# The identity matrix made on GpSimd instead of loaded, and one more idle product behind each of the first two fronts

## The diff under test

SyncE no longer loads the identity. GpSimd writes zeros over it and then, with an affine selection, puts 1.0 where row and column agree; TensorE waits for that instead. Behind each of the first two fronts TensorE runs two products on `hid0` instead of one.

```diff
@@ sync
             load_piece(0)
-            sp.dma_start(ident[:], ident_in).then_inc(S["ident_loaded"], 16)
             load_piece(1)
             load_projection(K)
@@ tensor
             pe.wait_ge(S["idle_ready"], 1)
             keep_clock(6, width=PW)
-            pe.wait_ge(S["ident_loaded"], 16)
+            pe.wait_ge(S["ident_made"], 2)
             front(0)
-            keep_clock(1, width=PW)
+            keep_clock(2, width=PW)
             front(1)
-            keep_clock(1, width=PW)
+            keep_clock(2, width=PW)
             pe.wait_ge(S["idle_ready"], 2)
@@ gpsimd
+            pool.memset(ident[:], 0.0).then_inc(S["ident_made"], 1)
+            pool.wait_ge(S["ident_made"], 1)
+            pool.affine_select(ident[:], ident[:], [[1, P]], ALU.not_equal, 1.0, base=0, channel_multiplier=-1) \
+                .then_inc(S["ident_made"], 1)
             for e in range(E):
                 pool.memset(iota[:, e:e + 1], float(e)).then_inc(S["r_consts"], 1)
```

More of the change, by code:

```diff
@@ L234, in update_piece @@
             return U - UA if U < UB else U - UB if U < UC else U - UC if U < UD else U - UD
-        names = ("ident_loaded consts late_consts wk_raw wq_raw wv_raw wc_raw w1_raw w2_raw sel_raw out_stored "
+        names = ("ident_made consts late_consts wk_raw wq_raw wv_raw wc_raw w1_raw w2_raw sel_raw out_stored "
                  "idle_ready half_ready wa_hi wa_lo "
```

## The program it belongs to

```python
x = x + _layernorm(_L0_attn_ref(_layernorm(x), L0_attn_W, L0_attn_b))      # qkv projection, column norms
x = x + _layernorm(_L0_ffn_ref(_layernorm(x), gate, up, down in 4-bit codes with scales))
x = x + _layernorm(_L1_attn_ref(_layernorm(x), Wq, Wk, Wv, Wu, Wo))        # linear attention, 16 heads
x = x + _layernorm(_L1_ffn_ref(_layernorm(x), gate_w, w1, b1, w2, b2))     # 8 experts, top 2
```

## Baseline

| | before |
|---|---|
| time, median of 3 (us) | 273.15 (273.05 to 273.42) |
| profiled execution, its own time (us) | 272.7 |
| its span, slowest core (us) | 270.9 (core 3) |
| spans of cores 0 to 7 (us) | 270.1, 270.4, 270.8, 270.9, 268.8, 269.6, 269.6, 270.1 |
| mean granted TensorE clock, cores 0 to 7 | 0.994, 0.988, 0.985, 0.988, 0.994, 0.992, 0.993, 0.991 |
| busy on core 3: PE, VectorE, ScalarE, GpSimd | 93%, 67%, 45%, 36% |

### One profiled run, no edit

The page is one execution under the profiler, slowest core; times in us unless marked ns, Lnnn a source line. Parts: engine busy times, 40 slices in busy tenths (PEclk is TensorE's granted clock), DMA queues, the critical chain, the costliest instruction groups (busy, mean ns, idle before and its releaser), DMA issues.

```text
span 270.9 us, 4039 instructions; the slowest of 8 cores (268.8 to 270.9 us)
## 1 busy us (share of the span) xinstructions
PE 252.1 (93%) x1437; PEld 212.7 (79%) x1437; DVE 180.8 (67%) x404; ACT 122.1 (45%) x214; POOL 97.6 (36%) x134
## 2 busy tenths in 40 slices
PE   7799897999999999999979999999999797999990
PEld 5688457888888888888868888898788366988990
DVE  2799976988989864427884533379744876563654
ACT  1498832465455434232512427453345521563412
POOL 2158456776776850006670005304200344100002
PEclk9799999999999999999999999999999999999997
DMA  5944300233230023000000084000000000000002
GB/s 126 253 148 120 116 0 2 60 107 97 87 92 27 2 64 129 2 0 0 2 0 0 1 269 175 1 2 0 0 0 2 0 0 1 2 0 2 0 0 79
DMA packets 8467, 13.36 MB, mean 49 GB/s; under 512 B 1376, under 2 KB 7536, under 8 KB 8192
## 3 DMA queue, kind: packets, MB, share of 16 engines
q1 hardware_dynamic: 8448, 13.11, 16.4%
HBM read 12.58 MB, written 0.52 MB: 48 GB/s over the span
## 4 chain that ended last, share of the span: by engine, by line
PE 76%; DVE 10%; issue 4%; ACT 4%; POOL 2%; DMA 2%; SPq 0%; DVEq 0%; POOLq 0%; ACTq 0%
PE ps L336 23%; PE ps L338 22%; PE ps L337 22%; PE ps L352 3%; PE ps L346 2%; DMA x<-x_in 2%; DVE xn L901 2%; DVE xl L909 1%; PE ps L597 1%; ACT qT L739 1%; PE ps L491 1%; DVE ps L986 1%; POOL frstd L1324 1%; ACT xh L671 1%; DVE hsum L1168 1%
## 5 line engine op out<-in xcount | busy, mean ns | idle before, releaser
L336 PE MATMUL ps<-xl,wfh 128*128 128x512 f32 (+1 forms) x136 | 52.6, 387 | 2.9 <-DVE hid L1059 1.5
L338 PE MATMUL ps<-xh,wfl 128*128 128x512 f32 (+1 forms) x136 | 52.0, 382 | 0.0
L337 PE MATMUL ps<-xh,wfh 128*128 128x512 f32 (+1 forms) x136 | 51.7, 380 | 0.0
L758 ACT ACTIVATE hh<-hid 128x512 fp32r<-128x512 f32 x32 | 20.2, 632 | 49.3 <-DVE hid L1059 49.3
L1065 DVE TENSOR_TENSOR hl<-hid,hh 128x512 fp32r<-128x512 f32 x32 | 29.6, 926 | 15.5 <-ACT hh L758 15.5
L336 PE MATMUL ps<-wfl,hh 128*128 128x256 f32 x128 | 36.2, 283 | 0.0
L337 PE MATMUL ps<-wfh,hh 128*128 128x256 f32 x128 | 36.2, 283 | 0.0
L338 PE MATMUL ps<-wfh,hl 128*128 128x256 f32 x128 | 36.2, 283 | 0.0
L1379 POOL TENSOR_TENSOR weight<-code,sc 128x384 f32<-128x384 fp8e4 x32 | 32.2, 1027 | 8.9 <-DVE code L961 8.9
L1059 DVE TENSOR_TENSOR hid<-hid,ps 128x512 f32<-128x512 f32 x32 | 21.7, 677 | 20.0 <-PE ps L338 12.7
L336 PEld LDWEIGHTS ps<-xl,wfh 128*128 128x128 f32 x136 | 25.6, 189 | 7.5 <-DVE hid L1059 1.7
(11 more groups left out here) (188 smaller groups left out, 551.6 us busy)
## 6 DMA issues: line engine op xcount, KB each, us to landing
pk<-packed SPq DMA_DIRECT2D x16, 192.0 KB, 2.4
sc<-scales SPq DMA_DIRECT2D x16, 192.0 KB
w1raw<-w SPq DMA_DIRECT2D x1, 1408.0 KB, 8.1
w2raw<-w SPq DMA_DIRECT2D x1, 1408.0 KB, 12.3
x<-x_in SPq DMA_DIRECT2D x4, 256.0 KB, 6.5
wcraw<-wl SPq DMA_DIRECT2D x1, 1024.0 KB, 6.5
waraw<-wqkv SPq DMA_DIRECT2D x3, 256.0 KB, 6.6
out<-x SPq DMA_DIRECT2D x2, 256.0 KB, 2.9
```

What stands on the lines that cost most here:

```text
L336: pe.matmul(dst, ah, bl, start=start and k == 0, stop=False, skip_group_check=not group_check)
L337: pe.matmul(dst, ah, bh, start=False, stop=False, skip_group_check=not group_check)
L338: last = pe.matmul(dst, al, bh, start=False, stop=stop and k == n - 1, skip_group_check=not group_check)
L758: act.activation(hh[n % SLOTS][:], hid[par][:], ACT.Copy).then_inc(S["hid_hi"], 1)
```

## On the chip

Run time went down by 0.57%.

The changed kernel takes 271.9 us (median of 8, 271.26 to 277.16) against 273.29 us (median of 8) for the kernel before: ratio 0.9943, 95% interval 0.9932 to 0.9954, faster by 0.57%. Later, beside the experiments, it took 271.52 us against 273.34 us, ratio 0.9909 (0.9874 to 0.9945). In a few executions here, that of 277.16 us among the 8 and one of 276.54 us among the later 4, cores of one die show a lower clock and are over 1% longer; they count in the medians and not in the ratios. The prediction was 272.85 us with a range from 272.1 to 273.8: the right side, but the gain of 1.4 us is over four times the 0.3 us that its sum gave.

A forecast was written before the change was run, and what follows sets the result against it. The second quarter of x was taken to hold the first 13 us, where no engine is full. By core: -0.4 + 0.3, -0.45 + 0.85 or about 1 us gained; expected 0.3 us gain, 272.85 us, range 272.1 to 273.8.

The forecast's parts named there:

- Step 1: First 13 us: without the identity's load between the x loads, the second quarter and every later load come 0.3 to 0.5 us earlier.
- Step 2: TensorE's clock at the fronts: some fallen cores are spared; one moved to the upper clock gains about 1 us.
- Step 3: Between the fronts: one more product costs 0.85 us at the lower clock; at the upper 0.4 us, 0.1 us slack.
- The rival: Ahead of the second front and first projection: all fallen cores fall again, slowest pays 0.85 us twice, 273.9 us; chance 0.20.

## Afterwards

### Why the prediction was wrong

**The main cause.** The kernel is 0.57% faster because the load of the identity no longer stands between the loads of the first and the second piece of x. Beside the kernel before at 272.92 us: with that load taken out and one product kept behind each front the kernel took 271.05 us (ratio 0.9934); with the load merely issued behind the second piece, nothing made on GpSimd, and two products, 271.48 us (0.9944); with the load kept and only the products doubled, 273.6 us (1.0025).

**Step 1, the second piece and every later load come 0.3 to 0.5 us earlier: the mis-sized term.** The prediction priced the load by the 0.49 us that it holds the issuing queue. In the median core the second piece can be used 1.9 us earlier (statistics at 4.83 us, not 6.74 us), and the core ends 1.05 us earlier. A transfer that starts 0.49 us later does not land 0.49 us later here: the rate of the loads changes under it. Windows of the kernel before and of the changed one, core 4 in both (window us, length, clock, busy share of the DMA engines, GB/s):

```profile
3.00:4.00 1.00, 1.00 0.92 155
4.00:5.00 1.00, 1.00 0.84 166
5.00:6.00 1.00, 1.00 0.73 274
```

```profile
3.00:4.00 1.00, 1.00 1.29 237
4.00:5.00 1.00, 1.00 0.22 4
5.00:6.00 1.00, 1.00 0.62 227
```

In the changed kernel both pieces, 512 KB, have come into this core by 4.3 us, and then almost nothing moves for a microsecond (4 GB/s); that hole falls on the weights behind them. In the kernel before, the end of the second piece was still on its way in that stretch. Core 3 of the kernel before, whose piece came at 6.90 us (clock third from last):

```profile
4.00:5.00 1.00, 1.00 (x4) 0.82 (x3) 0.78 (x3) 0.00 (x0) 0.00 (x0) 1.00 0.79 132
5.00:6.00 1.00, 0.99 (x4) 0.47 (x3) 0.22 (x2) 0.00 (x0) 0.52 (x2) 1.00 0.84 122
```

Core 4 is the extreme. From 4 to 5 us the eight cores received 76 to 220 GB/s before; in the changed kernel three of them received 4 to 31 GB/s and the other five 84 to 251. That this slow stretch is what the tail of the piece runs into is a reading of these windows, not shown by a run. What stood in the way need not be large: 3 KB in its place brought the time back to 273.19 us, and 32 bytes brought the piece to 6.24 us and the time to 272.34 us. By the Trainium skill, "DMA: Bandwidth & Descriptors", section Specifications, a core gets up to about 358 GB/s from HBM, so the bytes of the identity alone, 64 KB, would be worth 0.18 us (an estimate). The runs show that the bytes do not give the price of this load, and they decide. Why few packets move after 4 us was not found; no run here isolates it.

**Step 2, the clock: the right effect for the wrong reason.** The prediction expected "the extra work" to move some cores to the upper clock (2.4 GHz), and a core so moved to gain about 1 us. The count of cores at the lower clock (1.2 GHz) did fall, from five to one. But it fell to one with the load taken out and one product as well, and stayed at five with two products and the load kept. What changed is how long TensorE was idle before: between its first products and the first front 2.08 us in the median core before, 0.83 us after. Over the profiles of the eight kernels run here the 18 cores that fell had been idle for 1.99 to 3.01 us there. The 46 that did not had been idle for 0 to 1.90 us, but for two at 2.11 and 2.38 us. That is a relation between cores: no run changed the idle time alone, with more products ahead of the first front and the load kept, say. In core 3 of the kernel before the clock over that stretch reads so (clock third from last):

```profile
7.00:8.00 1.00, 0.00 (x0) 0.00 (x0) 0.97 (x5) 0.00 (x0) 0.00 (x0) 1.00 0.90 286
8.00:9.00 1.00, 0.27 (x2) 0.30 (x3) 0.58 (x2) 0.63 (x1) 0.87 (x2) 0.79 0.89 229
9.00:10.00 1.00, 1.00 (x5) 0.95 (x4) 0.80 (x3) 0.15 (x1) 0.16 (x1) 0.50 0.87 243
...
12.00:13.00 1.00, 1.00 (x8) 0.80 (x7) 0.81 (x2) 1.00 (x3) 0.00 (x0) 1.00 1.02 294
```

TensorE is idle from 5.99 us, the clock falls as the front starts, and the transposes and the product run at half of it. The products behind a front come too late to prevent that. At 12 us, with TensorE busy since 8.73 us, the clock is back at 1.00.

The Trainium skill, "TensorE: Matmul & The Clock Gate", Part 1, says that the throttled state is the default and activity releases it. The trace agrees with the release. At the start the rows read 1.00, but there the lengths speak for the lower clock: the first twelve product instructions took 4.61 to 5.49 us in the eight cores before, 0.38 to 0.46 us each, where two took 0.85 us (0.43 each) at 0.50 behind a front. So a clock of 1.00 that is read ahead of the first front is not to be trusted, and "not fallen" means only that no fall is recorded later.

Why was TensorE idle for so long, when the first piece had come long before? Because of the order of work on VectorE. Core 3 before, timeline:

```profile
1.17 4.82 PE L346 MATMUL ps<-hid 128*128 128x256 f32 x12 [1.17 <-DVE hid L997]
...
5.70 0.71 POOL L1324 TENSOR_TENSOR frstd<-fvar,neghalf 128x2 f32<-128x2 f32 x1
...
6.92 0.75 DVE L886 BATCH_NORM_STATS2 fstats<-x 128x6 f32<-128x256 f32 x2 [1.70 <-DMA x<-x_in]
...
7.88 0.70 DVE L901 TENSOR_SCALAR xn<-x,fmv,frstd 128x256 f32<-128x256 f32 x2
```

GpSimd has all that the first piece's normalisation needs at 6.41 us, but VectorE does the second piece's statistics first, and those wait for the second piece. So its load holds the first front too, and an earlier landing shortens the idle stretch. Doing the first normalisation ahead of the second statistics would cut that stretch by another way; no run tries it.

A fall cost about 0.4 to 0.9 us: in the kernel before, the column sums came 23.4 us behind the second piece's statistics in the cores that kept the clock, and 23.8 to 24.3 us in those that fell. The price of about 1 us was of the right order; what was wrong is what spares a core.

**Step 3, one more product between the fronts costs 0.85 us at the lower clock, and at the upper 0.4 us less 0.1 us of slack: borne out for the instructions, not seen in the time.** On a core at the lower clock the two products took 1.71 us of the chain, not 0.85 us. With the load kept, and five cores fallen, the doubled products made the kernel 0.25% slower. At the upper clock, the next transposes began 0.86 us behind the start of two products (core 1, with the load issued behind the second piece) and 0.47 us behind the start of one (core 1, with the load taken out): 0.4 us. With the load gone, one core of eight pays the 0.86 us of the lower clock, and the time with one product (ratio 0.9934) and with two (0.9943) can't be told apart. That interval has room for the predicted 0.3 us as well as for nothing. The second product is no part of the gain that any run shows.

**Where the rest of the gain went.** The second piece came 1.9 us earlier, the column sums 1.0 us, the median core's end 1.05 us. Something else is last now. In core 4 of the changed kernel the chain of waits runs through the key weights (`waraw`); in core 7 VectorE waits for the third piece (chain, then timeline):

```profile
1.72 5.95 DMA waraw<-wqkv
7.66 0.02 issue
7.69 0.64 ACT wah L688
```

```profile
11.94 0.75 DVE L885 BATCH_NORM_STATS2 fstats<-x 128x6 f32<-128x256 f32 x2 [1.23 <-DMA x<-x_in]
```

In core 4 of the kernel before, the chain went through the second piece of x, which came at 5.92 us. Now those weights, there at 7.66 us, hold it.

**The rival, that all the cores fall again and the time is 273.9 us, did not come**, but it is nearly what the products alone do: 273.6 us with five cores fallen. Its own terms, twice 0.85 us less 0.45 us for the earlier load, would give 274.4 us and not 273.9; the prediction gives no working for the difference.

### What to carry to other kernels

Price a small load by what it stands ahead of, not by its bytes or its slot: look at which transfer the first work waits for, and let nothing, not even one packet, be issued between the loads of that work. Ask next what an earlier landing does to TensorE's idle stretch: here four cores fewer fell to the lower clock with it, and none fewer with an extra idle product behind the front. And read all eight cores: the rows of the slowest showed 0.49 us of a queue, while the medians over the cores, before and after, showed what it was worth. The time is that of the slowest core, so one fallen core can set it.

### What the runs showed of the hardware that was not expected

- A load of 32 bytes, 0.40 us of the issuing queue, made the 256 KB behind it usable 1.1 us later (6.24 us against 5.18 us in the median core, one profile each; another profile of the kernel without it gave 4.83 us).
- With two 256 KB loads first in the queue, core 4 received 237 GB/s from 3 to 4 us, 4 GB/s from 4 to 5 us and 227 GB/s from 5 to 6 us, while the weight loads had been issued since 1.72 us. Cores 0 and 2 received 31 and 16 GB/s from 4 to 5 us, the other five 84 to 251 GB/s.
- At the start of the span the rows give a granted clock of 1.00, yet twelve product instructions took 4.82 us in core 3 before, 0.40 us each, near the 0.43 us of the same instruction at 0.50.
- On GpSimd, zeroing a 128x128 float32 tile took 0.20 us and the affine selection over it 0.29 us.
